# Expert stage: gathered rows turned through a DRAM scratch and one VectorE transpose instead of four TensorE transposes

### What is the reference?

```python
def _L0_ffn_ref(hidden_states, gate_w, w_gate, w_up, w_down):   # D, F, E, TOP_K = 512, 384, 64, 8
    x = hidden_states.reshape(-1, D)                              # 8192 tokens
    scores = softmax(x @ gate_w.T)
    topk_w, topk_ids = top_k(scores, TOP_K)
    topk_w = topk_w / (topk_w.sum(-1, keepdims=True) + 1e-20)
    sort_idx = argsort(topk_ids.reshape(-1))
    sorted_tokens = x[sort_idx // TOP_K]                          # 65536 rows, grouped by expert
    g = ragged_dot(sorted_tokens, swapaxes(w_gate, 1, 2), group_sizes)
    u = ragged_dot(sorted_tokens, swapaxes(w_up, 1, 2), group_sizes)
    out = ragged_dot(silu(g) * u, swapaxes(w_down, 1, 2), group_sizes)
    ...                                                           # back to token order, weighted sum of 8

x = x + _L0_attn_ref(_layernorm(x), ...)
x = x + _L0_ffn_ref(_layernorm(x), ...)
```

### What was edited?

The transposes of x leave TensorE. SyncE stores the gathered tile to a DRAM scratch (keep) and loads it back (move) with its four groups of 32 rows and its four quarters of 128 columns exchanged, by four transfers in pieces of 512 bytes. One VectorE transpose, which turns each 32x32 block in place, then gives the rows of x by columns, in another order of columns; the host lays the rows of the gate and up weights out to match. The split into high and low parts now reads SBUF (xT) in place of PSUM. Two orders change: VectorE and ScalarE do the x work of tile t+1 ahead of the hidden work of tile t. The buffer of the gather is released by the store, not by TensorE.

```diff
--- before.py
+++ after.py
@@ -1315,6 +1315,7 @@
     GU_COLS = DC * F
     AHEAD = 5
     LATER = 7
+    QUADS = P // 32
     assert AHEAD + 1 < LATER < GROUP
     with ctx:
         def sb(name, shape, dt=F32):
@@ -1331,6 +1332,9 @@
         wlo = sb("wlo", [P, 2 * WCOLS], F32R)
         slot_b = sb("slot_b", [P, GROUP, 2], I32)
         xg = sb("xg", [P, GROUP, D])
+        xq = sb("xq", [P, QUADS, D])
+        xT = sb("xT", [P, 2, D])
+        rows_d = nc.dram_tensor("rows_by_quad", (QUADS, P, D), F32, kind="Internal").ap()
         xhi = sb("xhi", [P, 2, D], F32R)
         xlo = sb("xlo", [P, 2, D], F32R)
         sg = sb("sg", [P, 2, F])
@@ -1339,7 +1343,7 @@
         hlo = sb("hlo", [P, 2, F], F32R)
         y = sb("y", [P, 4, D])
         gate_b, up_b = psum[0:4:2], psum[1:4:2]
-        xT_b, hT_b = psum[4], psum[5]
+        hT_b = psum[5]
         down_b = psum[6:8]
 
         map_buffers, map_semaphores = tile_map
@@ -1348,8 +1352,10 @@
         slot_loaded = sems("slot_loaded", GROUP)
         gathered = sems("gathered", GROUP)
         added = sems("added", GROUP)
-        (XT_p, xhi_d, xlo_d, GU_p, silu_d, hm_d, HT_p, hhi_d, hlo_d, D_p, y_d) = (
-            sem("moe_" + m) for m in "XT_p xhi_d xlo_d GU_p silu_d hm_d HT_p hhi_d hlo_d D_p y_d".split())
+        kept = sems("kept", QUADS)
+        moved = sems("moved", QUADS)
+        (xT_d, xhi_d, xlo_d, GU_p, silu_d, hm_d, HT_p, hhi_d, hlo_d, D_p, y_d) = (
+            sem("moe_" + m) for m in "xT_d xhi_d xlo_d GU_p silu_d hm_d HT_p hhi_d hlo_d D_p y_d".split())
 
         def field(t, f):
 
@@ -1389,6 +1395,18 @@
                 return 16 * (t // per + 1) if t >= 0 else 0
             return (16 // per) * t + (16 - (16 // per) * j)
 
+        def rounds(t, j, per):
+
+            if isinstance(t, int):
+                return per * (t // QUADS + 1) if t >= 0 else 0
+            return (per // QUADS) * t + (per - (per // QUADS) * (j % QUADS))
+
+        def by_chunk(ap):
+            return ap.rearrange("p (k c j) -> p c k j", k=DC, c=QUADS)
+
+        def by_token(ap):
+            return ap.rearrange("p (c k j) -> p c k j", c=QUADS, k=DC)
+
         def low_weights(engine, ordinal, columns, high_done, done):
 
             engine.wait_ge(high_done, ordinal + 1)
@@ -1399,10 +1417,15 @@
 
         @block.vector
         def _(dve):
+            def turn_x(t, j):
+                dve.wait_ge(moved[j % QUADS], rounds(t, j, 64))
+                dve.transpose(xT[:, j % 2, :], xq[:, j % QUADS, :]).then_inc(xT_d, 1)
+
             def low_x(t, j):
                 dve.wait_ge(xhi_d, t + 1)
                 need(dve, GU_p, t - 1)
-                dve.tensor_tensor(xlo[:, j % 2, :], xT_b[:, :], xhi[:, j % 2, :].bitcast(F32), ALU.subtract).then_inc(xlo_d, 1)
+                dve.tensor_tensor(by_chunk(xlo[:, j % 2, :]), by_token(xT[:, j % 2, :]), by_chunk(xhi[:, j % 2, :]).bitcast(F32),
+                                  ALU.subtract).then_inc(xlo_d, 1)
 
             def hidden(t, j):
                 dve.wait_ge(silu_d, t + 1)
@@ -1417,12 +1440,14 @@
             dve.wait_ge(map_there, 32)
             last = last_group(dve)
             low_weights(dve, 0, GU, gu_hi, gu_split)
+            turn_x(0, 0)
             low_x(0, 0)
             low_weights(dve, 0, DOWN, down_hi, down_split)
 
             def step(t, j):
+                turn_x(t + 1, j + 1)
+                low_x(t + 1, j + 1)
                 hidden(t, j)
-                low_x(t + 1, j + 1)
                 low_h(t, j)
 
             run(dve, step, last)
@@ -1442,6 +1467,22 @@
                 first = sp.value_load(field(t, 0), min_val=0, max_val=TABLE_ROWS - P)
                 hold(sp, (map_there, 32), (added[j], turns(t - GROUP, j, GROUP)))
                 sp.dma_start(slot_b[:, j, :], slots_d[bass.ds(first, P), :]).then_inc(slot_loaded[j], 16)
+
+            def keep(t, j):
+
+                if isinstance(t, int) and t < 0:
+                    return
+                hold(sp, (map_there, 32), (gathered[j % GROUP], turns(t, j % GROUP, GROUP)), (moved[j % QUADS], rounds(t - QUADS, j, 64)))
+                sp.dma_start(rows_d[j % QUADS, :, :], xg[:, j % GROUP, :]).then_inc(kept[j % QUADS], 16)
+
+            def move(t, j):
+
+                if isinstance(t, int) and t < 0:
+                    return
+                hold(sp, (map_there, 32), (kept[j % QUADS], rounds(t, j, 16)), (xT_d, t - QUADS + 1))
+                for q in range(QUADS):
+                    sp.dma_start(xq[32 * q:32 * q + 32, j % QUADS, :].rearrange("p (c n) -> p c n", c=QUADS),
+                                 rows_d[j % QUADS, :, q * P:(q + 1) * P].rearrange("(c p) n -> p c n", c=QUADS)).then_inc(moved[j % QUADS], 16)
 
             def after_split(t):
 
@@ -1455,6 +1496,8 @@
 
             def step(t, j):
                 slots(t, j)
+                keep(t - 2, j - 2)
+                move(t - 3, j - 3)
                 after_split(t - LATER)
 
             load(0)
@@ -1462,11 +1505,16 @@
             end = last_tile(sp, last)
             for j in range(AHEAD):
                 slots(end + (1 + j), j)
+                if j < 3:
+                    keep(end + (j - 1), GROUP - 2 + j)
+                if j < 4:
+                    move(end + (j - 2), GROUP - 3 + j)
             for j in range(LATER):
                 after_split(end + (1 + j - LATER))
             ordinal = sp.value_load(field(end, 1), min_val=0, max_val=E - 1)
 
             hold(sp, (map_there, 32), (raw_loaded, 16 * (ordinal + 3)), *((slot_loaded[j], 16 * last + 32) for j in range(AHEAD)),
+                 *((moved[(GROUP - 1 + j) % QUADS], rounds(end + j, GROUP - 1 + j, 64)) for j in range(-2, 2)),
                  *((added[j], 16 * last + 16) for j in range(GROUP)))
 
         @block.gpsimd
@@ -1477,7 +1525,7 @@
             def gather(t, j):
                 j = j % GROUP
 
-                hold(pool, (map_there, 32), (slot_loaded[j], turns(t, j, GROUP)), (XT_p, t - GROUP + 1))
+                hold(pool, (map_there, 32), (slot_loaded[j], turns(t, j, GROUP)), (kept[j % QUADS], rounds(t - GROUP, j, 16)))
                 pool.indirect_dma_start(xg[:, j, :], None, h2_d, bass.IndirectOffsetOnAxis(ap=slot_b[:, j, 0:1], axis=0)).then_inc(
                     gathered[j], 16)
 
@@ -1539,9 +1587,9 @@
                     high_weights(ordinal, *columns, done)
 
             def high_x(t, j):
-                act.wait_ge(XT_p, t + 1)
+                act.wait_ge(xT_d, t + 1)
                 need(act, GU_p, t - 1)
-                act.activation(xhi[:, j % 2, :], xT_b[:, :], ACT.Copy).then_inc(xhi_d, 1)
+                act.activation(by_chunk(xhi[:, j % 2, :]), by_token(xT[:, j % 2, :]), ACT.Copy).then_inc(xhi_d, 1)
 
             def silu(t, j):
                 act.wait_ge(GU_p, t + 1)
@@ -1564,8 +1612,8 @@
             high_weights(0, *DOWN, down_hi)
 
             def step(t, j):
+                high_x(t + 1, j + 1)
                 silu(t, j)
-                high_x(t + 1, j + 1)
                 before, now = beginning(t - 1), beginning(t)
                 if not is_first(t):
                     weigh(t - 1, j - 1)
@@ -1582,14 +1630,6 @@
         def _(pe):
             pe.wait_ge(map_there, 32)
             last = last_group(pe)
-
-            def transpose_x(t, j):
-                j = j % GROUP
-                pe.wait_ge(gathered[j], turns(t, j, GROUP))
-                need(pe, xlo_d, t)
-                for c in range(DC):
-                    last = nc.tensor.transpose(xT_b[:, c * P:(c + 1) * P], xg[:, j, c * P:(c + 1) * P], ident)
-                last.then_inc(XT_p, 1)
 
             def products(out, parts, weights, at, width, start, stop):
 
@@ -1630,11 +1670,8 @@
                     last = products(down_b[b][:, :], h_parts, (whi, wlo), half + (2 * GU_COLS + c * D), D, c == 0, c == FC - 1)
                 last.then_inc(D_p, 1)
 
-            transpose_x(0, 0)
-
             def step(t, j):
                 gate_up(t, j)
-                transpose_x(t + 1, j + 1)
                 if not is_first(t):
                     down(t - 1, j - 1)
                 transpose_hidden(t, j)
@@ -1653,11 +1690,14 @@
         w = np.asarray(w)
         return np.ascontiguousarray(w.T.reshape(-1, P, w.shape[0]).transpose(1, 0, 2))
 
-    def expert_columns(w):
+    def expert_columns(w, quads=False):
 
         w = np.asarray(w)
         e, o, i = w.shape
-        return w.transpose(0, 2, 1).reshape(e, i // P, P, o).transpose(0, 2, 1, 3).reshape(e, P, i // P * o)
+        w = w.transpose(0, 2, 1)
+        if quads:
+            w = w.reshape(e, P // 32, i // P, 32, o).transpose(0, 2, 1, 3, 4)
+        return w.reshape(e, i // P, P, o).transpose(0, 2, 1, 3).reshape(e, P, i // P * o)
 
     arrays = {
         "x": np.ascontiguousarray(np.asarray(L0_attn_out).reshape(TOKENS, D)),
@@ -1667,7 +1707,8 @@
         "w_beta": columns(L0_attn_W_beta),
         "decay": np.ascontiguousarray(np.asarray(L0_attn_decay)),
         "w_route": columns(L0_ffn_gate_w),
```

(3 more changed lines are left out.)

### What did one profiled run look like?

How to read it: one execution, slowest core, us unless ns; L and a number is a source line. 1 busy time by engine, 2 the same in 40 slices (tenths; PEclk the granted TensorE clock), 3 DMA queues, 4 the chain that set the end, 5 groups by cost and what they waited for, 6 DMA issues and landing times.

```text
span 5529.0 us, 146113 instructions
## 1 busy us (share of the span) xinstructions
PE 5325.6 (96%) x39556; PEld 4855.5 (88%) x39557; DVE 2197.3 (40%) x5031; ACT 1949.8 (35%) x3966; POOL 3188.7 (58%) x2320
## 2 busy tenths in 40 slices
PE   7999999999959999999999999999999999999998
PEld 6888888888849999999999999999999999999998
DVE  5888877777742222222222222222222222222222
ACT  3333333333223333333333333333333333333333
POOL 4677777777754555555555555555555545555554
PEclk9999999999979999999999999999999999999999
DMA  2111111011025554555554554555555455445544
GB/s 84 36 36 37 36 36 36 27 36 35 29 68 123 111 109 107 123 111 116 115 112 105 125 110 104 124 112 109 118 112 110 108 123 108 108 108 123 111 107 105
DMA packets 258359, 504.77 MB, mean 91 GB/s; under 512 B 118402, under 2 KB 118659, under 8 KB 249412
## 3 DMA queue, kind: packets, MB, share of 16 engines
q0 software_dynamic: 138640, 287.15, 27.7%
q1 hardware_dynamic: 119476, 214.36, 11.8%
HBM read 319.88 MB, written 181.48 MB: 91 GB/s over the span
## 4 chain that ended last, share of the span: by engine, by line
PE 69%; DMA 1%; issue 0%; ACT 0%; ACTq 0%; DVE 0%; SPq 0%; POOLq 0%; POOL 0%
PE bank L1597 21%; PE bank L1599 20%; PE bank L1598 20%; PE bank L1591 4%; PE bank L1618 3%; DMA out<-y,slot_b 0%; DMA raw<-in_w_experts 0%; DMA slot_b<-slots 0%; DMA xg<-h_rows,slot_b 0%; ACT whi L1523 0%; DVE wlo L1395 0%; ACTq L1529 0%; POOLq L1495 0%; POOL out L1488 0%; ACTq L1530 0%
## 5 line engine op out<-in xcount | busy, mean ns | idle before, releaser
L1597 PE MATMUL bank<-whi,xhi 128*128 x4352 | 1514.1, 348 | 11.0 <-issue 6.4
L1598 PE MATMUL bank<-wlo,xhi 128*128 x4352 | 1467.0, 337 | 0.0
L1599 PE MATMUL bank<-whi,xlo 128*128 x4352 | 1466.9, 337 | 0.0
L1488 POOL DMA_INDIRECT out<-y,slot_b x544 | 859.6, 1580 | 919.7 <-DMA out<-y,slot_b 585.7
L1481 POOL DMA_INDIRECT xg<-h_rows,slot_b x549 | 545.2, 993 | 867.1 <-DMA slot_b<-slots 317.8
L1410 DVE TENSOR_TENSOR hm<-sg,bank 128x384 f32<-128x384 f32 x544 | 301.4, 554 | 1610.3 <-ACT sg L1549 1610.3
L1597 PEld LDWEIGHTS bank<-whi,xhi 128*128 128x128 f32 x4352 | 817.3, 188 | 31.2 <-issue 25.3
L1415 DVE TENSOR_TENSOR hlo<-bank,hhi 128x384 fp32r<-128x384 f32 x544 | 303.4, 558 | 1302.1 <-ACT hhi L1554 1302.1
L1598 PEld LDWEIGHTS bank<-wlo,xhi 128*128 128x128 f32 x4352 | 818.2, 188 | 0.0
L1599 PEld LDWEIGHTS bank<-whi,xlo 128*128 128x128 f32 x4352 | 816.4, 188 | 0.0
L1560 ACT ACTIVATE y<-bank,slot_b 128x512 f32<-128x512 f32 x544 | 374.9, 689 | 1104.5 <-PE bank L1599 995.7
(11 more groups left out here) (213 smaller groups left out, 7560.5 us busy)
## 6 DMA issues: line engine op xcount, KB each, us to landing
raw<-in_w_experts SPq DMA_DIRECT2D x66, 2304.0 KB, 10.0
x<-in_x SPq DMA_DIRECT2D x64, 256.0 KB, 2.6
out<-x SPq DMA_DIRECT2D x64, 256.0 KB, 3.1
h_rows<-h SPq DMA_DIRECT2D x64, 256.0 KB, 2.0
slot_b<-slots SPq DMA_DIRECT2D x549, 1.0 KB, 1.7
xg<-h_rows,slot_b POOLq DMA_INDIRECT x549, 3.8
out<-y,slot_b POOLq DMA_INDIRECT x544, 4.7
slots<-pay,posi POOLq DMA_INDIRECT x512, 2.1
```

Source lines behind the costliest of these rows:

```text
L1488: pool.indirect_dma_start(out_d, bass.IndirectOffsetOnAxis(ap=slot_b[:, j, 0:1], axis=0), y[:, j % 4, :], None, compute_op=ALU.add).then_i ...
L1597: nc.tensor.matmul(out, hi, w_hi[:, bass.ds(at, width)], start=start, stop=False)
L1598: nc.tensor.matmul(out, hi, w_lo[:, bass.ds(at, width)], start=False, stop=False)
L1599: return nc.tensor.matmul(out, lo, w_hi[:, bass.ds(at, width)], start=False, stop=stop)
```

### What were the times without the change?

| | |
|---|---|
| median of 3 runs | 5542.43 us (5533.84 to 5551.35) |
| profiled execution | 5530.75 us, span 5529.0 us |
| granted TensorE clock, mean | 0.984 |
| busy over the span | PE 96%, PEld 88%, DVE 40%, ACT 35%, POOL 58% |
| DMA | 504.77 MB, mean 91 GB/s |
| share of the chain that ended last | PE 69% |
| mean DMA busy share, 2600 to 3600 us | 0.51 |

### What did the forecast say?

TensorE, busy without a gap, set the time before; its 190 us saving alone gave about 5350 us. With added DMA and late adds, the likeliest tile was 7.3 us, 136 us more in all: 5680 us, range 5350 to 5960.

### What happened to the run time?

The edit cost 9.3% of the run time.

| | before | after |
|---|---|---|
| median | 5541.45 us (4 runs, 5533.84 to 5551.35) | 6058.97 us (4 runs, 6047.34 to 6062.92) |
| ratio to before | 1 | 1.0929, 95% interval 1.0906 to 1.0953 |
| profiled span | 5529.0 us | 6061.1 us |
| granted TensorE clock, mean | 0.984 | 0.944 |
| low split of x on VectorE | 376.5 us, mean 691 ns | 958.4 us, mean 1758 ns |

The account below looks back on a forecast made before the run.

Parts of the forecast that it names:

- DMA engines nearly full: Expert stage: storing and reloading rows raises DMA work from 58 to 84 to 121 engine-us a tile, against 107 available.
- adds that land late: GpSimd already waits 585.7 us for its own previous add; each add landing a microsecond later lengthens a serial chain.
- The sum for TensorE: Expert stage: removing four transposes and matmuls saves 0.35 of 7.05 us a tile, 190 us over 544 tiles.
- The added VectorE transpose: VectorE, expert stage: costs about as much as the present split, 0.7 us, beside the matmuls and off the path.
- Rows come late behind the weight transfers: Store and load queue behind 2.3 MB weight transfers; the five tiles of lead shrink, and VectorE holds up hidden rows.

### Why the prediction had the direction and missed the size and the cause

The measured change is +517.5 us (5541.45 to 6058.97 us, ratio 1.0929); the prediction was 5680 us, +136 us, with a range up to 5960 us. The main cause: the change moved one operand of VectorE's low split of x from PSUM to SBUF, so that the split now reads SBUF twice, and in every case seen such an instruction did not finish while GpSimd's low split of the weights ran. At one such place it took 6.98 us in place of 0.69; TensorE stood idle for 5.44 us, and then ran at a granted clock of 0.50, at 0.32 us per matmul in place of 0.17, for some 18 matmuls. Of TensorE's 66 waits of over 1 us for the hidden rows (silu(gate) times up, which VectorE makes next), 61 (351 us) stand behind such a split, about one per expert, and 4 behind late rows. The number that shows the cause: in the kernel before, with that operand alone put in SBUF and no transfer added, the time rose from 5532.07 to 5964.21 us.

The account of the whole expert stage, which became 530 us longer: TensorE was idle for 524.1 us in place of 18.5, and busy for 3900.3 us in place of 3875.9. Without the transposes, 190 us by the prediction's sum, it should have been busy for about 3686 us. The some 214 us more are, by this estimate, the price of a mean granted clock of 0.94 in place of 1.00.

That the direction came out right is in part luck. The 136 us forecast were argued from DMA engines nearly full and adds that land late, and neither set the time.

- **The sum for TensorE: four transposes out of the way save 0.35 us a tile, 190 us.** The saving is real, but a part of it did not arrive. The transposes had covered the time in which TensorE's sequencer works off its registers before the next gate and up product; without them a hole of 0.21 and 0.35 us shows there. In the changed kernel the gate and up products of two undisturbed tiles start at 3016.31 and 3023.14 us, 6.83 us apart, against the 6.70 forecast and 7.05 before, so 0.22 of the 0.35 us arrived. The median tile of the stage went only from 7.10 to 7.01 us. With the register reads moved ahead (and the transpose written to PSUM) it was 6.67 us. That move gave back 94, 132 and 53 us on three kernels, so this term was too large as it stood, and the reason is known.
- **"The added VectorE transpose runs beside the matmuls and is off the path."** The size is right, 704 ns against an estimate of 0.7 us. But the change to the split behind it was put at nothing, without a reason: this is the step that failed. VectorE's work on x was not off the path. Its low split took up to 7.02 us, and TensorE waited 387.9 us for the hidden rows, most of it because they stood behind the split. The Trainium skill, "SBUF — State Buffer", section "SBUF: two separate sides", states that VectorE and GpSimd share a pair of ports, that a VectorE instruction with two SBUF inputs needs it against a GpSimd instruction that reads SBUF, and that the loser "fully blocks". The traces agree: the split starts 0.29 us after GpSimd's and ends 0.56 us after it, and all 128 long splits end so. In the kernel before, whose split reads PSUM, the longest of 545 took 693 ns.
- **The DMA engines would be nearly full or past full, 84 to 121 engine-us a tile of 107.** The measured value is near the lower bound, and the conclusion was wrong: 0.66 x 16 x 8.13 us = 86 a tile, where 8.13 us is 4424.4 us over 544 tiles, so the 512-byte pieces cost about what their bytes do. On average there was room. In the 10 us around a 2.3 MB weight load the share was 1.01, measured with the weight loads on ScalarE's queue and the rows issued ahead of SyncE's wait for an old add, and a row load took 9.76 us to land there.
- **Adds that land later lengthen GpSimd's serial chain.** This did not set the time. The median landing went from 4.7 to 5.0 us, and GpSimd's waits for its own previous add fell from 585.7 us to about 200 us, since TensorE became slower than the chain.
- **Rows come late behind the weight transfers and hold up the hidden rows on VectorE.** The mechanism is real, and in the measured kernel it was mostly hidden: 181.1 us of waits. It came to the front as soon as the low split ran freely. With the transpose written to PSUM the time was 6042.45 us, only 17 us better (the ratios of 1.0914 and 1.0929 have overlapping intervals), and the waits were 617.0 us. TensorE now had 64 waits of over 1 us for hidden rows behind late rows of x, 423 us in all. Two causes cover each other here: each stops TensorE about once per expert at the same place, and taking away the first leaves nearly the whole loss. With the weight loads on ScalarE's queue, the same transpose into PSUM was worth 200 us (6214.72 against 6015.19 us). That the load stands behind the weights in one queue is not needed for it to come late: with the weights on ScalarE's queue the waits were 589.3 us and the time 6015.19 us. With the store and load of rows taken ahead of SyncE's wait for an old add as well, the waits fell to 277.1 us and the time to 5839.56 us.
- **The clock was left out of the prediction.** Each hole costs twice: its own 5 to 8 us, and then some 3 us of matmuls at half the clock. Over the expert stage the mean granted clock was 0.94 in place of 1.00.

What stays open: 310 us over the kernel before remain at 5839.56 us. Its trace shows rows that still land late during weight loads and a clock of 0.97 in place of 1.00, but no run took the weight load's pressure away, so how much of the 310 us that explains is not shown. Another part may be ScalarE's: since it issues the weight loads, it stands idle ahead of its high split of x for 295.6 us in all, up to 9.6 us at a time, while its sequencer reads registers and branches; in the changed kernel it never does. No run separates the two.

### What carries over to other kernels?

When a tile moves from PSUM to SBUF, go through every instruction that reads it: a VectorE instruction with one PSUM operand ran freely beside GpSimd's long tensor instructions, with two SBUF operands it did not end before they did. Compare the lead of a new transfer (how long before its use it is issued) with the landing time during the largest transfer of the kernel (here about 10 us, where the row load, the gathers and the adds had medians of 2.0, 3.7 and 5.0 us), not with the mean DMA share. And when undoing the suspected cause changes almost nothing, look in the trace for a second wait at the same place before giving the theory up.

### What did the runs show of the hardware that was not expected?

- A VectorE subtraction of 128x512 floats from two SBUF operands took up to 7.02 us beside a GpSimd subtraction of 128x3072, and its record shows the whole time as busy. The group of VectorE then reads 958.4 us busy, of which about 580 us (958.4 - 545 x 0.693) are waiting.
- A row load on SyncE's queue took 9.76 us to land although the 2.3 MB load was issued later and on ScalarE's queue. The Trainium skill, "DMA: Bandwidth & Descriptors", section "Queues, rings and completion order", states that each DMA engine takes the queues with work in turn, a packet at a time. The trace agrees: the small packets of SyncE's queue went one by one between weight packets of 18 KB, so the second queue gave no quick way past the large load, with the engines at a share of 1.01.
- Removing four short matmuls per tile exposed 0.21 to 0.35 us of TensorE's sequencer, which in the kernel before stood behind them.
